# Group-norm centring with each partition's own first-chunk mean on VectorE, the group average taken beside the first turn

**Profiler page.** How to read it: one execution, slowest core, us unless ns; L and a number is a source line. 1 busy time by engine, 2 the same in 40 slices (tenths; PEclk the granted TensorE clock), 3 DMA queues, 4 the chain that set the end, 5 groups by cost and what they waited for, 6 DMA issues and landing times.

```text
span 1440.6 us, 23426 instructions
## 1 busy us (share of the span) xinstructions
PE 1368.6 (95%) x7531; PEld 1179.4 (82%) x7531; DVE 1031.8 (72%) x2239; ACT 873.8 (61%) x1385; POOL 2.2 (0%) x12
## 2 busy tenths in 40 slices
PE   4669999999999999999999999999999999999999
PEld 3557888888888888888888888888888888888887
DVE  4686777877677886777777776787767778776642
ACT  4445566765657566575665756566565657656454
POOL 0000000000000000000000000000000000000000
PEclk9778999999999999999999999999999999999999
DMA  9211445454444545344453534445354454543223
GB/s 323 93 44 66 132 133 169 140 177 130 143 159 139 168 140 170 121 150 144 157 170 119 177 118 159 147 154 176 109 166 143 132 168 140 176 131 112 79 99 128
DMA packets 109752, 205.40 MB, mean 143 GB/s; under 512 B 10032, under 2 KB 11184, under 8 KB 109616
## 3 DMA queue, kind: packets, MB, share of 16 engines
q1 hardware_dynamic: 108288, 201.37, 43.3%
q10 hardware_dynamic: 1328, 2.36, 0.5%
HBM read 103.03 MB, written 100.66 MB: 141 GB/s over the span
## 4 chain that ended last, share of the span: by engine, by line
PE 83%; DVE 9%; issue 4%; ACT 2%; DMA 1%; DVEq 0%; SPq 0%; ACTq 0%
PE main L373 16%; PE main L375 16%; PE main L374 16%; DVE pooled L827 4%; PE bank_f L417 3%; PE bank_f L485 3%; PE bank_c L373 2%; PE bank_c L375 2%; PE bank_c L374 2%; PE bank_d L373 2%; PE bank_d L375 2%; PE bank_d L374 2%; PE gram_b L375 2%; PE gram_b L374 2%; PE bank_d L485 1%
## 5 line engine op out<-in xcount | busy, mean ns | idle before, releaser
L626 ACT ACTIVATE staged<-main,small 128x512 f32<-128x512 f32 x384 | 265.2, 691 | 352.2 <-PE main L375 351.9
L373 PE MATMUL main<-x_hi,m_hi 128*128 128x512 f32 x1152 | 471.4, 409 | 2.9 <-ACT staged L626 1.5
L375 PE MATMUL main<-x_hi,m_lo 128*128 128x512 f32 x1152 | 451.4, 392 | 0.0
L374 PE MATMUL main<-x_lo,m_hi 128*128 128x512 f32 x1152 | 450.3, 391 | 0.0
L814 DVE SCALAR_TENSOR_TENSOR x_lo<-xs,small,x_hi 128x1536 fp32r<-128x1536 f32 x128 | 232.3, 1815 | 144.8 <-ACT x_hi L617 144.8
L827 DVE TENSOR_REDUCE pooled<-xs 128x384 f32<-128x1536 f32 x128 | 223.4, 1746 | 46.3 <-DMA xs<-x 38.7
L375 PEld LDWEIGHTS main<-x_hi,m_lo 128*128 128x128 f32 x1152 | 216.2, 188 | 48.0
L373 PEld LDWEIGHTS main<-x_hi,m_hi 128*128 128x128 f32 x1152 | 217.0, 188 | 44.2 <-issue 2.6
L374 PEld LDWEIGHTS main<-x_lo,m_hi 128*128 128x128 f32 x1152 | 217.2, 189 | 39.8
L617 ACT ACTIVATE x_hi<-xs,small 128x1536 fp32r<-128x1536 f32 x128 | 201.5, 1574 | 0.0
L638 ACT ACTIVATE squares<-xs,small 128x1536 bf16<-128x1536 f32 x128 | 200.9, 1569 | 0.0
(11 more groups left out here) (178 smaller groups left out, 2019.1 us busy)
## 6 DMA issues: line engine op xcount, KB each, us to landing
xs<-x SPq DMA_DIRECT2D x128, 768.0 KB, 5.5
y<-staged SPq DMA_DIRECT2D x384, 256.0 KB, 4.0
xs<-L_conv_qk_w ACTq DMA_DIRECT2D x1, 1152.0 KB, 7.6
xs<-L_conv_v_w ACTq DMA_DIRECT2D x1, 576.0 KB, 11.5
xs<-L_conv_proj_w ACTq DMA_DIRECT2D x1, 576.0 KB, 13.1
small<-L_conv_temperature SPq DMA_DIRECT2D x4, 0.4 KB, 8.8
small<-L_conv_qk_b SPq DMA_DIRECT2D x2, 1.5 KB, 7.0
small<-L_conv_v_b SPq DMA_DIRECT2D x1, 1.5 KB, 5.1
```

The costliest lines, as they stand in the source:

```text
L373: nc.tensor.matmul(dst, lhs[0], rhs[0], start=start, stop=False, skip_group_check=skip)
L374: nc.tensor.matmul(dst, lhs[0], rhs[1], start=False, stop=False, skip_group_check=skip)
L375: return nc.tensor.matmul(dst, lhs[1], rhs[0], start=False, stop=stop, skip_group_check=skip)
L626: nc.scalar.activation(staged[:, u % STAGES, :], main_bank[u % 3][:, :], ACT.Identity, bias=bias[:, NT * s.parity + o:NT * s.parity + o + ...
```

**Old kernel.**

| | before |
|---|---|
| time, median of 3 (lowest to highest) | 1442.44 us (1441.19 to 1442.44) |
| profiled execution, its time | 1442.54 us |
| its span | 1440.6 us |
| granted TensorE clock, mean of the span | 0.985 |
| TensorE matmul busy | 1368.6 us (95%) |
| VectorE busy | 1031.8 us (72%) |
| ScalarE busy | 873.8 us (61%) |
| chain that ended last | PE 83%, DVE 9%, issue 4%, ACT 2%, DMA 1% |

**Reference program.**

```python
def _gn(v, G=32, eps=1e-5):
    g = v.reshape(B_, G, C_ // G, H_, W_)
    m = jnp.mean(g, axis=(2, 3, 4), keepdims=True)
    s = jnp.var(g, axis=(2, 3, 4), keepdims=True)
    return ((g - m) / jnp.sqrt(s + eps)).reshape(v.shape)

v = conv1x1(x, v_w, v_b).reshape(B, nh, hd, H * W)
x_ = x.reshape(B, C, Hd, DOWN, Wd, DOWN).mean(axis=(3, 5))
qk = conv1x1(x_, qk_w, qk_b).reshape(B, 2, nh, hd, Hd * Wd)
q, k = l2_normalised(qk[:, 0]), l2_normalised(qk[:, 1])
attn = softmax(jnp.einsum('bhdn,bhen->bhde', q, k) * temperature)
out = conv1x1(jnp.einsum('bhde,bhen->bhdn', attn, v), proj_w, proj_b)
x = x + out        # all of this on _gn(x)
```

**Change tried.** The partition's own mean of chunk 0, not the group's, becomes the shift. VectorE takes it by itself, and centres chunk 0 right there at u=0. The matmul with `group_avg` moves from u=3 to the end of the turn of chunk 0 at u=5 and averages these own shifts over the group. VectorE then keeps the group's value (`group_ref`) and the difference to the own one (`offset`), and corrects the statistics by it.

```diff
@@ constants, tiles
-    SHIFT_AT = 3
+        group_ref = cols(1)
+        offset = cols(1)
+        spread = cols(1)
@@ TensorE
-            def shift(s):
-                pe.wait_ge(chunk_sum_ready, s.b + 1)
-                wait_count(pe, xT_lo_ready, NCH * s.b)
-                nc.tensor.matmul(bank_f[:, 0:1], group_avg[:, :], chunk_sum, start=True, stop=True)\
-                    .then_inc(shift_done, 1)
@@ TensorE, turn(s, j)
+                if j == 0:
+                    last = nc.tensor.matmul(bank_f[:, C:C + 1], group_avg[:, :], neg_shift[:, s.parity:s.parity + 1],
+                                            start=True, stop=True)
                 last.then_inc(turned, 1)
@@ TensorE, intake(s, u)
-                if u == SHIFT_AT:
-                    shift(s)
@@ VectorE, take_pool(s, j)
                 if j == 0:
                     nc.vector.tensor_reduce(chunk_sum, dst, AX.X, ALU.add).then_inc(chunk_sum_ready, 1)
-                else:
-                    centre(s, j)
-
-            def take_shift(s):
-                dve.wait_ge(shift_done, s.b + 1)
-                nc.vector.tensor_scalar(neg_shift[:, s.parity:s.parity + 1], bank_f[:, 0:1], -1.0 / (NT * CH), None,
-                                        ALU.mult).then_inc(shift_ready, 1)
-                dve.wait_ge(shift_ready, s.b + 1)
-                centre(s, 0)
+                    dve.wait_ge(chunk_sum_ready, s.b + 1)
+                    nc.vector.tensor_scalar(neg_shift[:, s.parity:s.parity + 1], chunk_sum, -1.0 / (NT * CH), None,
+                                            ALU.mult).then_inc(shift_ready, 1)
+                    dve.wait_ge(shift_ready, s.b + 1)
+                centre(s, j)
@@ VectorE, xT_low(s, j)
+                if j == 0:
+                    nc.vector.tensor_copy(group_ref, bank_f[:, C:C + 1])
+                    nc.vector.tensor_tensor(offset, bank_f[:, C:C + 1], neg_shift[:, s.parity:s.parity + 1],
+                                            ALU.subtract).then_inc(ref_read, 1)
@@ VectorE, intake(s, u)
-                if u == SHIFT_AT - 1:
-                    take_shift(s)
@@ VectorE, partition_stats(s)
-                link(nc.vector.tensor_scalar(mv[:, 0:1], all_sums, 1.0 / (NT * NPOS), None, ALU.mult))
-                nc.vector.tensor_scalar(mv[:, 1:2], all_squares, 1.0 / (NT * HW), None, ALU.mult)\
+                dve.wait_ge(ref_read, s.b + 1)
+                link(nc.vector.scalar_tensor_tensor(out=mv[:, 0:1], in0=all_sums, scalar=1.0 / (NT * NPOS), in1=offset,
+                                                    op0=ALU.mult, op1=ALU.add))
+                link(nc.vector.scalar_tensor_tensor(out=spread, in0=mv[:, 0:1], scalar=2.0, in1=offset,
+                                                    op0=ALU.mult, op1=ALU.subtract))
+                link(nc.vector.tensor_tensor(spread, spread, offset, ALU.mult))
+                nc.vector.scalar_tensor_tensor(out=mv[:, 1:2], in0=all_squares, scalar=1.0 / (NT * HW), in1=spread,
+                                               op0=ALU.mult, op1=ALU.add)\
                     .then_inc(stats_ready, 1)
@@ VectorE, group_scale(s)
                 link(nc.vector.tensor_tensor(negmean[:, s.parity:s.parity + 1],
-                                             neg_shift[:, s.parity:s.parity + 1], gmv[:, 0:1], ALU.subtract))
-                nc.vector.tensor_tensor(delta, gmv[:, 0:1], rstd, ALU.mult).then_inc(mean_ready, 1)
+                                             group_ref, gmv[:, 0:1], ALU.subtract))
+                link(nc.vector.tensor_tensor(delta, gmv[:, 0:1], offset, ALU.subtract))
+                nc.vector.tensor_tensor(delta, delta, rstd, ALU.mult).then_inc(mean_ready, 1)
```

More of the change, by code:

```diff
@@ L116, in conv_attention_program @@
         squares = sb("squares", [P, NT * CH], mybir.dt.bfloat16)
-        small = sb("small", [P, 103])
+        small = sb("small", [P, 106])
         st = work[:, 0:C].rearrange("p (b e) -> p b e", b=NT)
@@ L163, in conv_attention_program @@
         ones_col = xT_hi[:, 0, C:C + 1].bitcast(F32)
[L164 to L170, removed]
+        kq_bias = small[:, 85:91].rearrange("p (s b) -> p s b", s=2)
+        kq_bias_flat = small[:, 85:91]
+        assert cursor[0] <= 85, cursor
+        temp = small[:, 91:94]
+        bp = small[:, 94:97]
+        bv = small[:, 97:100]
+        bias = small[:, 100:106]
         main_bank = [ctx.enter_context(nc.psum_tensor(f"main{i}", [P, CH], F32)) for i in range(3)]
@@ L203, in conv_attention_program @@
         chunk_sum_ready = sem("chunk_sum_ready")
-        shift_done = sem("shift_done")
+        ref_read = sem("ref_read")
         shift_ready = sem("shift_ready")
@@ L575, in _ @@
             for j in range(NCH):
-                if j == 0:
-                    shift(fixed(0))
                 if j == WEIGHTS_AFTER:
@@ L1056, in _ @@
             take_pool(fixed(0), 0)
-            take_shift(fixed(0))
             for j in range(NCH):
```

**Forecast.** TensorE was taken to bound the kernel (95% busy). Waits saved -3.6, unbroken stream -5, taken back before the norm products +2, start +0.8: about -6 us, giving 1436.6 us, between 1432 and 1441.5.

**Effect.** New time over old: 1.0032, so close to no change.

The changed kernel takes 1446.76 us (median of 11 runs, 1442.76 to 1448.05) beside 1441.89 us for the kernel before on the same chip (11 runs, 1439.13 to 1444.56). The ratio is 1.0032, with a 95% interval of 1.0024 to 1.0040: slower by 4.9 us, where 6 us of gain were forecast.

What follows compares the result with a forecast made beforehand.

Steps and rivals of the forecast that it cites:

- The gain on TensorE: Shift no longer an event of its own at u=3: 3.6 us of waits and 5 us of broken stream saved.
- the wait for the chunk sum: At u=3 TensorE no longer waits for VectorE's chunk sum: 3.6 us saved in five steps.
- the first part: Group average moved from u=3 behind the turn at u=5: 0.33 us saved in some 15 images, 5 us.
- Counting operations at 0.2 us each: Five small VectorE operations added per image, about 0.2 us each with their links, 1 us in all.
- The later group scale costs about 0.8 us in the start: In the start, where no units hide the chain, the later group scale adds about 0.8 us.
- I take back about 0.4 us in five steps, 2 us: Before the norm products at u=7, three added VectorE operations and TensorE's earlier arrival return 2 us of gain.
- The idle 0.89 us: VectorE's idle time before the norm products at u=7, in steps where the shift was waited for; TensorE's earlier arrival uses it up.
- the statistics free: Two added VectorE operations in the statistics, two units before TensorE asks for them, cost nothing.
- The strongest way to the other side: VectorE sets turn 2 in all 14 steps, 0.5 us added each, 7 us: 1447 us; slower had chance 0.08.

**Why the prediction was wrong.**

**The gain on TensorE: right in mechanism and size.** I had forecast that taking the group average out of the stream at u=3 and putting it behind the turn saves 0.33 us per image, and that the wait for the chunk sum goes. It did: 0.32 us in step 4, and no wait for the chunk sum is left (3.6 us in five steps before). Only 14 steps have such a matmul in their stream, not 15, so the first part comes to 4.5 us instead of 5.

**The main cause of the slower time was no term of the sum: where VectorE's code lies.** The sum gave 6 us of gain and the kernel lost 4.9 us, by two costs of nearly the same size, of which this is the larger: it had counted the added operations by their time alone and put their place in the program at nothing. The change adds 30 instructions to VectorE's program up to the end of the loop of two images per round, so that the loop's closing branch is at place 765 of VectorE's compiled program instead of 735. VectorE then stands still for about 2.5 us instead of 1.4 us at each return to the loop's head. Moving the changed kernel's VectorE code down by 12 places, with one-column memsets in idle time and nothing else, brought the standstill to 1.28 to 1.60 us and the time from 1446.8 to 1440.0 us, 2.4 us under the kernel before. And it is not the change's own arithmetic: the kernel before with its branch at the same place 765 took 1450.3 us, 8 us more than as it was, and 1441.9 us with the branch at 777. (In its profiled execution some 5 us of the loss came with a granted clock at its lower level behind three of the five returns, which the changed kernel doesn't show.) Counting operations at 0.2 us each, as I did, can't see this. The Trainium skill's page "Runtime: NRT & Kernel Launch", section "Instruction fetch mechanics", says that the sequencer prefetches instructions strictly in sequence and that a taken branch to a place outside what is held forces a fetch before execution goes on. The traces agree as far as they go: at each return VectorE stands still for 1.3 us or more, with a burst of 8 KB instruction packets at it, and for 2.4 to 2.7 us where a third packet falls into that burst. That this third packet is VectorE's is argued from its timing and not shown by itself.

**"The later group scale costs about 0.8 us in the start": right there, and missed in the steady part.** In the start it came to 0.84 us, 0.64 for the order and 0.20 for the added subtraction. I had priced the order (own shift and centring at u=0, ahead of the group scale) in the start alone. It is the second cause: with the centring put back behind the group scale, the changed kernel took 1441.8 us, 4.9 us less, although the standstill stayed. The way it costs in the steady part can be seen in a step without the branch. The late group scale makes ScalarE wait for it longer ahead of the high part of the gram matrix (1.62 us instead of 0.78 in step 4), so ScalarE's split of a later chunk is late, VectorE waits 0.28 us for it instead of not at all, reaches the norm products with none of its 0.89 us of idle time left, and is 0.2 us later for the turn of chunk 2 (turn 2). In a step behind the branch the same makes TensorE wait for the evacuation of unit 3, up to 1.0 us. I had followed VectorE's added work to the norm products on VectorE alone, and not through ScalarE, whose in-order program puts an evacuation behind that wait.

**"I take back about 0.4 us in five steps, 2 us": too small.** The wait ahead of turn 2 grew from 3.2 to 8.1 us: about 0.2 us in each step without the branch, where I had expected nothing, and 0.67 us in the five behind the branch. The idle 0.89 us that I had counted on was there in all steps from 1 to 13, and not only in the five in which the shift was waited for, and in the changed kernel it is gone in all of them. The wait is 7.8 us with the code moved and 3.2 us with the late centring, so it belongs to the order, not to the five added operations by themselves, as I had it.

**The start.** Unit 0 of step 0 began 1.7 us later in the changed kernel's profile: 0.54 us by the end of the first image's intake (0.33 us of it already there when the first pooling began, the rest in line with the two reads of the group value), 0.39 us for the two operations in the statistics, 0.64 us for the order and 0.20 us for the subtraction in the group scale. I had called the statistics free, thinking of the steady part, where they have two units to hide behind; in the start they have none. Another 1.6 us went in unit 0, where the matmuls start 0.43 us apart instead of 0.23. The views by windows of before and after show the granted clock (third number from the end):

```profile
125.00:135.00 10.00, 10.00 (x51) 8.45 (x50) 6.27 (x27) 4.02 (x8) 0.00 (x0) 1.00 0.21 79
```

```profile
125.00:135.00 10.00, 8.67 (x36) 7.21 (x37) 7.64 (x33) 3.29 (x5) 0.00 (x0) 0.83 0.07 26
```

That is a stretch at the lower of its two levels (1.2 instead of 2.4 GHz), after a start in which the engine was often idle and the granted clock was below 1 in both profiles. With the code moved by 12 places unit 2 began only 1.65 us later than before, with 100 places 4.0 us later, and with 100 places and the late centring 0.6 us earlier. So this part varies from execution to execution by more than the operations explain, and I don't charge it to the change.

**The whole.** With the code moved by 100 places and the centring put back behind the group scale, the change took 1435.9 us, 6.3 us under the kernel before. That this is the 6 us of the forecast is luck. The forecast had 8.6 us of gain on TensorE less 2.8 us for the start and for the added operations; that kernel has no such cost at turn 2 (3.2 us of waits, as before), but waits 2.4 us for the centring ahead of turn 0 where the forecast had no wait. So the forecast was right for what TensorE has to do, and wrong for what reaches TensorE through the other engines.

The strongest way to the other side that I had named, VectorE setting turn 2 in every step with 0.5 us of added operations on the path each time, gave 1447 us, and 1446.8 us was measured. That is luck too. The wait at turn 2 did grow in nearly every step, but by 4.9 us in all and not 7, and it went with the order, while the five operations stayed; and the larger cost was not in it.

**What to carry to other kernels.**

In a kernel with a loop, a change that adds or takes away instructions ahead of or inside the loop also moves its closing branch, and at an unlucky place VectorE stood still for about 1.2 us more at each return: look at the "issue" idle time of each engine at the branch in both profiles before believing that a small difference belongs to the change, and try a few filler instructions in idle time. An operation moved up on an engine off the critical path delays everything behind it there; follow the first value that another engine waits for (here the group scale, for ScalarE, and through an evacuation for TensorE), not only the engine's own busy time. Two costs that had hidden in different waits added up when both were taken away (5.8 and 4.9 us alone, 10.9 us together), so one that brings back only part of the loss isn't refuted as a cause.

**What the runs showed of the hardware that was not expected.**

Twelve instructions that run once, in idle time, were worth 8.5 us of 1440 (the kernel before with 30 and with 42 of them: 1450.3 and 1441.9 us), and 6.7 us in the changed kernel (1446.8 and 1440.0 us). Part of the former went through the clock: behind a wait of TensorE of 1.6 to 1.8 us the granted clock was at its lower level for a stretch at three of five returns, and those steps lost 2.2 to 2.9 us instead of 0.9. An additional instruction packet per loop round is harmless in itself: it was there at places 765 and 777 alike, with standstills of about 2.5 and 1.4 us. Only three places were tried in each kernel (735, 765 and 777; 765, 777 and 865), and only VectorE's code was moved, so where exactly the costly stretch begins and ends, and whether the other engines have one, stays open.
